# Causal attention between two expert layers: score products of two heads in 64-row tiles, mask added on TensorE, maxima of head pairs

### Which function is being tuned?

```python
def _L0_attn_ref(x, Wq, bq, Wk, bk, Wv, bv, Wm, bm):     # x (2, 1024, 128), H = 16 heads of HS = 8
    q, k, v = heads(Wq, bq), heads(Wk, bk), heads(Wv, bv)
    scores = jnp.einsum('bhqd,bhkd->bhqk', q, k) / SCALE
    causal_mask = jnp.arange(seq)[None, :] > jnp.arange(seq)[:, None]
    scores = jnp.where(causal_mask, jnp.float32(-1000000000000.0), scores)
    probs = jax.nn.softmax(scores, axis=-1)
    attn = jnp.einsum('bhqk,bhkd->bhqd', probs, v)
    return attn.transpose(0, 2, 1, 3).reshape(bs, seq, H * HS) @ Wm + bm

x = x + 0.5 * _L0_ffn_ref(_layernorm(x), ...)    # 16 experts of 64, top 2, and a shared one of 256
x = x + _L0_attn_ref(_layernorm(x), ...)
x = x + 0.5 * _L0_ffn_ref(_layernorm(x), ...)
```

### What was edited?

Six part products instead of nine are stacked (48 rows, with the two shift rows 50), so two heads fit in the 128 rows, one in each 64-row tile. A turn of the first pass computes two heads with two products on the two row tiles into two neighbouring banks; on the diagonal the mask is added by four further products (identity times mask, in two halves of 64 rows), and DVE takes a plain maximum over both banks. So there are 24 turns per group instead of 48, in two pairs of banks. `scores_t` still computes one head per product, in the order 0, 2, 1, 3, which alternates the row tiles. The stacks in DRAM are built by the stores (12 stores per chunk of 512 tokens instead of 4) and read by one load per stack and chunk instead of one for Q and three for K; both batch items have SBUF stacks of their own, so loads of the second no longer wait for groups of the first.

```diff
+PRODUCTS = [(0, 0), (0, 1), (1, 0), (1, 1), (0, 2), (2, 0)]
+GROUP = P // 2
+PAIRS = HQ // 2
-ROWS = 9 * HS
+ROWS = len(PRODUCTS) * HS
...
-OLD = 5
-TURNS = HALF0[:OLD] + ["max1"] + HALF0[OLD:] + HALF1[:2] + ["max0"] + HALF1[2:]
+HALF0 = [(0, p, i, 0) for i in range(TC) for p in range(PAIRS)]
+HALF1 = [(1, p, i, piece) for i in range(TC) for p in range(PAIRS) for piece in range(2)]
+OLD = 2
+TURNS = HALF0[:OLD] + ["max1"] + HALF0[OLD:] + HALF1[:1] + ["max0"] + HALF1[1:]
...
-O_BANK, A_BANKS, ST_BANKS = 0, (1, 2, 3, 4), (5, 6, 7)
+O_BANK, A_BANKS, ST_BANKS = 0, ((1, 2), (3, 4)), (5, 6, 7)
+EARLY_BANKS = (4, 5)
+HEADS = (0, 2, 1, 3)
...
-        Qs = sb("Qs", [P, NQ, CB, HQ, CH], BF16)
+        Qs = sb("Qs", [P, B, NQ, CB, PAIRS, CH], BF16)
...
                 sp.wait_ge(part2_ready, k + 1)
-                for n in range(NQ):
-
-                    sp.dma_start(parts[k // CB, k % CB, n, :, :, :, :, :].rearrange("s a d h t -> (d h) (s a) t"),
-                                 qp[k % 2][n * HQ * HS:(n + 1) * HQ * HS, :, :, :].rearrange("p s a t -> p (s a) t"))\
-                        .then_inc(parts_stored, 16)
+                for w in range(2):
+                    for x, product in enumerate(PRODUCTS):
+                        sp.dma_start(rows[w, k // CB, k % CB, :, :, x * HS:(x + 1) * HS, :, :]
+                                     .rearrange("n g d p t -> (n g) (d p) t"),
+                                     qp[k % 2][:, w, product[w], :]).then_inc(parts_stored, 16)
...
-                half, h, i, piece = turn
-                w = CH if half > piece else (i + 1) * P
-                pe.matmul(ps[:, bank, 0:w], Qs[:, n, half, h, i * P:(i + 1) * P], Ks[:, n, piece, h, 0:w],
-                          start=True, stop=True).then_inc(a_psum, 1)
+                half, p, i, piece = turn
+                diag = half == piece
+                w = (i + 1) * P if diag else CH
+                for g in range(2):
+                    r = g * GROUP
+                    ins = pe.matmul(ps[:, banks[g], 0:w], Qs[r:r + ROWS, b, n, half, p, i * P:(i + 1) * P],
+                                    Ks[r:r + ROWS, b, n, piece, p, 0:w], start=True, stop=not diag)
+                if diag:
+                    for x in range(2):
+                        for g in range(2):
+                            r = g * GROUP
+                            ins = pe.matmul(ps[:, banks[g], i * P + x * GROUP:w], eye2[r:r + GROUP, x, :],
+                                            mask2[r:r + GROUP, x, x * GROUP:P], start=False, stop=x == 1)
+                ins.then_inc(a_psum, 1)
...
-                pe.matmul(ps[:, st_bank(i), 0:w],
-                          Ks[:, n, j // TC, h, (j % TC) * P:(j % TC + 1) * P],
-                          Qs[:, n, cc, h, CH - w:CH], start=True, stop=True).then_inc(st_psum, 1)
+                r = slice(g * GROUP, g * GROUP + SHIFT + 2)
+                pe.matmul(ps[:, st_bank(i), 0:w], Ks[r, b, n, j // TC, p, (j % TC) * P:(j % TC + 1) * P],
+                          Qs[r, b, n, cc, p, CH - w:CH], start=True, stop=True).then_inc(st_psum, 1)
...
-                if half > piece:
-                    dve.reduce_max(dst, ps[:, bank, :], AX.X).then_inc(a_done, 1)
-                else:
-                    w = (i + 1) * P
-
-                    dve.tensor_tensor_reduce(out=ps[:, bank, 0:w], in0=ps[:, bank, 0:w], in1=mask[:, CH - w:CH], scale=1.0,
-                                             scalar=-3e38, op0=ALU.add, op1=ALU.max, accum_out=dst).then_inc(a_done, 1)
+                w = (i + 1) * P if half == piece else CH
+                dst = m2[:, N % 2, p:HQ:PAIRS, i, piece] if half else mmx[:, N % 2, 0, p:HQ:PAIRS, i]
+                dve.reduce_max(dst, ps[:, banks[0]:banks[1] + 1, 0:w], AX.X).then_inc(a_done, 1)
```

More of the change, by code:

```diff
@@ L54 @@
 EPS = 1e-5
+STORES = 2 * len(PRODUCTS)
 BIG = -1e30
-HALF0 = [(0, h, i, 0) for i in range(TC) for h in range(HQ)]
-HALF1 = [(1, h, i, p) for i in range(TC) for h in range(HQ) for p in range(2)]
-OLD = 5
-TURNS = HALF0[:OLD] + ["max1"] + HALF0[OLD:] + HALF1[:2] + ["max0"] + HALF1[2:]
+HALF0 = [(0, p, i, 0) for i in range(TC) for p in range(PAIRS)]
+HALF1 = [(1, p, i, piece) for i in range(TC) for p in range(PAIRS) for piece in range(2)]
+OLD = 2
+TURNS = HALF0[:OLD] + ["max1"] + HALF0[OLD:] + HALF1[:1] + ["max0"] + HALF1[1:]
 NTURN = len(TURNS)
@@ L87, in cost @@
     def cost(turn):
-        half, h, i, piece = (0, 0, 0, 0) if isinstance(turn, str) else turn
-        return 150 + (CH if half > piece else (i + 1) * P)
+        if isinstance(turn, str):
+            return 500
+        half, p, i, piece = turn
+        return 100 + 2 * (CH if half > piece else (i + 1) * P)
     slots = [(u, h) for u in range(NU) for h in range(HQ)]
@@ L117 @@
 EARLY_TURNS = len(EARLY_KS)
+EARLY_BANKS = (4, 5)
+HEADS = (0, 2, 1, 3)
 def early_at():
[L122 to L125, removed]
+    places = [(2, 0), (2, 1), (3, 0), (4, 0), (5, 0), (6, 0), (7, 0), (8, 0), (9, 0)]
+    return dict(zip((((NCH - 1, f), half) for f, half in places), EARLY_KS, strict=True))
 EARLY_AT = early_at()
-TWO_FROM = 2 * 3
 SECOND_Y = {(CB, 0): 0, (CB, 4): 1, (NCH - 1, 4): 2}
@@ L142, in st_bank, with banks_of @@
     return ST_BANKS[i % len(ST_BANKS)] if i < NLAST else LAST_BANKS[(i - NLAST) % len(LAST_BANKS)]
[L145 to L149, removed]
+def banks_of(a):
+    return EARLY_BANKS if a < EARLY_TURNS else A_BANKS[a % len(A_BANKS)]
 def turns_before(a):
-    if a < EARLY_TURNS:
-        return a - 1 if a > TWO_FROM else a
-    return max(EARLY_TURNS, a - len(A_BANKS) + 1)
+    return a if a < EARLY_TURNS else max(EARLY_TURNS, a - len(A_BANKS) + 1)
 def macaron(nc, x_in, w_gate, w_up, w_down, w_route, Wq, bq, Wk, bk, Wv, bv, Wm, bm, out):
@@ L190, in macaron @@
         neg_half = sb("neg_half", [P, TC])
-        mask = sb("mask", [P, CH], BF16)
+        mask = sb("mask", [P, P], BF16)
+        eye2 = sb("eye2", [P, 2, P], BF16)
+        mask2 = sb("mask2", [P, 2, P], BF16)
         st = sb("st", [P, 2, TC, 6])
@@ L215, in macaron @@
         cT = sb("cT", [P, 2, CH], BF16)
-        Qs = sb("Qs", [P, NQ, CB, HQ, CH], BF16)
-        Ks = sb("Ks", [P, NQ, CB, HQ, CH], BF16)
-        pads = sb("pads", [P - ROWS, 2, CH], BF16)
+        Qs = sb("Qs", [P, B, NQ, CB, PAIRS, CH], BF16)
+        Ks = sb("Ks", [P, B, NQ, CB, PAIRS, CH], BF16)
+        pads = sb("pads", [B * CB * NQ * 2, 2, CH], BF16)
         Vs = sb("Vs", [P, B, TB, H, VC])
@@ L245, in macaron @@
         ps = ctx.enter_context(nc.psum_tensor("ps", [P, 8, CH], F32))
-        parts = nc.dram_tensor("parts", [B, CB, NQ, 2, 3, HS, HQ, CH], BF16, kind="Internal").ap()
+        rows = nc.dram_tensor("rows", [2, B, CB, NQ, 2, GROUP, PAIRS, CH], BF16, kind="Internal").ap()
         out_v = out.rearrange("(n p) d -> p n d", p=P)
@@ L285, in macaron @@
         parts_stored = sem("parts_stored")
-        stack_loaded = [sem(f"stack_loaded{n}") for n in range(NQ)]
+        stack_loaded = [[sem(f"stack_loaded{c}{n}") for n in range(NQ)] for c in range(CB)]
+        pieces_loaded = sem("pieces_loaded")
         shift_loaded = [sem(f"shift_loaded{h}") for h in range(2)]
@@ L324, in _ @@
             sp.wait_ge(pads_done, 1)
-            for stack, value in ((Qs, 0), (Ks, 1)):
-                sp.dma_start(stack[ROWS:P, :, :, :, :].rearrange("r n c h t -> r (n c h) t"),
-                             pads[:, value, :].unsqueeze(1).broadcast_to([P - ROWS, NQ * CB * HQ, CH])).then_inc(pads_loaded, 16)
+            for w in range(2):
+                sp.dma_start(rows[w, :, :, :, :, ROWS:, :, :].rearrange("b c n g r p t -> (b c n g) (r p) t"),
+                             pads[:, w, :].unsqueeze(1).broadcast_to([B * CB * NQ * 2, PAIRS * (GROUP - ROWS), CH]))\
+                    .then_inc(pads_loaded, 16)
@@ L329, in store_parts @@
+            sp.wait_ge(sel_done, 1)
+            sp.wait_ge(mask_done, 1)
+            for src, dst in ((identb, eye2), (mask, mask2)):
+                for g in range(2):
+                    sp.dma_start(dst[g * GROUP:(g + 1) * GROUP, 0, :], src[0:GROUP, :]).then_inc(pieces_loaded, 16)
+                    sp.dma_start(dst[g * GROUP:(g + 1) * GROUP, 1, :], src[GROUP:P, :]).then_inc(pieces_loaded, 16)
             def store_parts(k):
                 sp.wait_ge(part2_ready, k + 1)
-                for n in range(NQ):
-                    sp.dma_start(parts[k // CB, k % CB, n, :, :, :, :, :].rearrange("s a d h t -> (d h) (s a) t"),
-                                 qp[k % 2][n * HQ * HS:(n + 1) * HQ * HS, :, :, :].rearrange("p s a t -> p (s a) t"))\
-                        .then_inc(parts_stored, 16)
+                for w in range(2):
+                    for x, product in enumerate(PRODUCTS):
+                        sp.dma_start(rows[w, k // CB, k % CB, :, :, x * HS:(x + 1) * HS, :, :]
+                                     .rearrange("n g d p t -> (n g) (d p) t"),
+                                     qp[k % 2][:, w, product[w], :]).then_inc(parts_stored, 16)
```

(84 more changed lines are left out.)

11 lines of the change are left out of this document (4 added, 7 removed).

### Where does the old version spend its time?

The page is one execution under the profiler, slowest core; times in us unless marked ns, Lnnn a source line. Parts: engine busy times, 40 slices in busy tenths (PEclk is TensorE's granted clock), DMA queues, the critical chain, the costliest instruction groups (busy, mean ns, idle before and its releaser), DMA issues.

```text
span 517.4 us, 8252 instructions
## 1 busy us (share of the span) xinstructions
PE 469.8 (91%) x2680; PEld 247.1 (48%) x2680; DVE 414.0 (80%) x1283; ACT 304.5 (59%) x641; POOL 180.8 (35%) x183
## 2 busy tenths in 40 slices
PE   0699889879896899999999999999998999999995
PEld 0367656646562333333333333333343776777773
DVE  4869858877868989999999998999855778697853
ACT  1545436445352677767777776877767544445443
POOL 6465434434452312111120203030321334444553
PEclk9999989999997899999999999999999999999999
DMA  8850000400612251303020200000000000001000
GB/s 252 177 115 1 1 2 0 94 14 9 160 32 61 63 152 33 96 1 94 1 93 4 72 25 3 1 2 3 2 1 1 1 1 1 0 2 42 1 21 20
DMA packets 18031, 21.38 MB, mean 41 GB/s; under 512 B 2692, under 2 KB 15428, under 8 KB 17988
## 3 DMA queue, kind: packets, MB, share of 16 engines
q1 hardware_dynamic: 17988, 20.86, 15.8%
HBM read 12.79 MB, written 4.19 MB: 33 GB/s over the span
## 4 chain that ended last, share of the span: by engine, by line
PE 61%; DVE 12%; ACT 3%; issue 2%; POOL 1%; POOLq 0%; DVEq 0%; ACTq 0%
PE ps L892 13%; PE ps L879 12%; PE ps L860 11%; PE ps L700 4%; PE ps L701 4%; PE ps L702 4%; DVE m L1186 2%; DVE ps L1190 2%; PE ps L760 2%; PE ps L744 2%; PE ps L758 2%; PE ps L757 2%; DVE pr L1102 2%; ACT pr L679 1%; DVE xn L1030 1%
## 5 line engine op out<-in xcount | busy, mean ns | idle before, releaser
L679 ACT ACTIVATE pr<-ps 128x512 f32<-128x512 f32 (+3 forms) x384 | 159.4, 496 | 55.5 <-PE ps L879 55.3
L440 POOL TENSOR_TENSOR hl<-pr,hh 128x512 fp32r<-128x512 f32 x80 | 103.1, 1291 | 110.7 <-ACT hh L531 110.5
L1190 DVE CUSTOM_DVE_ANT_0 ps<-ps,mask 128x128 f32<-128x128 f32 (+3 forms) x256 | 121.5, 500 | 6.1 <-PE ps L860 5.0
L860 PE MATMUL ps<-Ks,Qs 128*128 128x512 bf16 (+3 forms) x384 | 117.1, 334 | 8.6 <-DVE m L1186 3.9
L879 PE MATMUL ps<-Qs,Ks 128*128 128x512 bf16 (+3 forms) x384 | 114.6, 332 | 0.8
L480 POOL TENSOR_SCALAR_AFFINE_SELECT pr<-pr 128x512 f32<-128x512 f32 x64 | 42.0, 656 | 180.2 <-ACT pr L679 180.2
L1186 DVE TENSOR_REDUCE m<-ps 128x1 f32<-128x512 f32 x128 | 87.6, 684 | 14.9 <-PE ps L860 14.9
L1093 DVE TENSOR_TENSOR pr<-ps,pr 128x512 f32<-128x512 f32 x80 | 55.1, 689 | 49.3 <-ACT pr L504 43.6
L504 ACT ACTIVATE pr<-ps 128x512 f32<-128x512 f32 x80 | 47.8, 598 | 74.8 <-PE ps L702 73.6
L892 PE MATMUL ps<-pr,Vs 128*9 128x512 f32 (+3 forms) x768 | 79.9, 488 | 2.4 <-ACT pr L679 1.8
L879 PEld LDWEIGHTS ps<-Qs,Ks 128*128 128x128 bf16 x384 | 35.7, 98 | 82.9 <-ACT pr L679 68.4
(11 more groups left out here) (125 smaller groups left out, 589.4 us busy)
## 6 DMA issues: line engine op xcount, KB each, us to landing
Qs<-parts SPq DMA_DIRECT2D x16, 288.0 KB
Ks<-parts SPq DMA_DIRECT2D x48, 96.0 KB
parts<-oT SPq DMA_DIRECT2D x16, 192.0 KB, 3.3
Qs<-pads SPq DMA_DIRECT2D x1, 1792.0 KB
Ks<-pads SPq DMA_DIRECT2D x1, 1792.0 KB
out_dram<-x SPq DMA_DIRECT2D x4, 256.0 KB, 2.3
x<-in_x SPq DMA_DIRECT2D x1, 768.0 KB, 9.9
oT<-in_w_gate SPq DMA_DIRECT2D x1, 640.0 KB, 4.7
```

The source lines that it names most:

```text
L440: pool.tensor_tensor(hl[:, g % 2, :], hid_h[:, g % 2, :], hh[:, g % 2, :].bitcast(F32), ALU.subtract)\
L679: act.activation(pr[:, U % NPB, h, 0:w], ps[:, st_bank(i), 0:w], ACT.Exp).then_inc(exp_done, 1)
L860: pe.matmul(ps[:, bank, 0:w], Qs[:, n, half, h, i * P:(i + 1) * P], Ks[:, n, piece, h, 0:w], start=True, stop=True).then_inc(a_psum, 1)
L1190: dve.tensor_tensor_reduce(out=ps[:, bank, 0:w], in0=ps[:, bank, 0:w], in1=mask[:, CH - w:CH], scale=1.0, scalar=-3e38, op0=ALU.add, op1=A ...
```

### How long did it take before?

| | before |
|---|---|
| median of 3 runs | 520.65 us (519.34 to 520.72) |
| the profiled execution | 519.11 us, span 517.4 us, clock 0.987 |
| PE busy | 469.8 us (91%) |
| PE weight loads busy | 247.1 us (48%) |
| DVE busy | 414.0 us (80%) |
| ACT busy | 304.5 us (59%) |
| POOL busy | 180.8 us (35%) |

### What was predicted before the run?

PE was taken to bound attention before, DVE after, at about 24 us a group: 520.6 - 25 (seven groups) - 3 (early turns) - 1 (last group) + 2 (stores), about 494 us, range 484 to 510.

### Did it help?

New time over old: 1.005, so close to no change.

The changed kernel takes 521.88 us (median of 20 runs, 519.23 to 527.79) against 519.21 us before (20 runs). The ratio is 1.005, 95% interval 1.0031 to 1.007: slower by half a per cent, where 26 us of gain were forecast. The profiled execution took 519.95 us, span 518.2 us, granted clock 0.972; it is one of the quick ones of its kernel.

The account below looks back on a forecast made before the run.

Parts of the forecast that it names:

- PE sets the pace before the change: Attention stage: PE busy 29.57 of 30 us at full clock, DVE 27.48, ACT 22.10; a group of four heads takes 27.7 us.
- Two tiles halve the turns, DVE falls to about 23 us, PE to 20 to 25 us: Attention group: two heads side by side save PE 4 us of turns; wider maxima take DVE from 25.3 to about 23.
- The 64 mask products: Short products added on PE in each attention group, estimated at 2 to 3 us as overlapping pairs.
- The transposed scores: PE in each attention group: about 8 of 27.7 us, perhaps cut by 0 to 4 us by two heads side by side.
- So the group becomes DVE bound at about 24 us: Attention group: DVE limits instead of PE, at about 24 us; seven groups times 3.6 us give 25 us of gain.
- Stores hold the shift load back nearly 5 us, 2 of them show: Behind the last chunk: twelve stores a chunk instead of four delay the shift load nearly 5 us, costing 2 us.
- the 3 us expected from fewer and cheaper early turns: Early score turns: fewer and cheaper, estimated to gain 3 us beyond the seven groups' 25 us.
- The last group: Last attention group: estimated to gain 1 us.
- The strongest way to slower: PE-bound groups: row tiles don't overlap, mask products cost 0.10 us each, 6.4 us in each of seven, about 565 us; slower 0.09.

### Why was the prediction wrong?

The main cause of the measured outcome has two parts: a group of the attention (four heads, both passes) gained 0.53 us, from 27.65 to 27.12 us, where 3.6 us were forecast, and the start of the attention lost time where a small gain was forecast. By the traces, the first group (group 0) ended about 4.8 us later than in the kernel before (with 1.5 us reckoned for a drop of the clock that only the trace of the kernel before has) and the next group lost 0.8 us; the later groups gave back about 3 us. Most of the loss at the start is the longer queue of stores, which was forecast to cost 2 us: with both waits on the last chunk's stores taken away, the changed kernel took 515.6 us instead of 521.9, which is 3.6 us under the 519.2 us of the kernel before. Seven groups at 0.53 us would be 3.7 us. That the two agree so well is partly luck, since even then group 0 ended 2.1 us later than before; but the sign is shown: without these waits the change is a small gain, with them a small loss.

**"PE sets the pace before the change": right.** PE was busy 27.33 of a group's 27.65 us.

**"Two tiles halve the turns, DVE falls to about 23 us, PE to 20 to 25 us": right.** A group's busy times fell from 27.33 to 24.84 us on PE, the upper end of the forecast, and from 25.44 to 23.14 us on DVE. The two products of a pair run at once: the trace shows both of a 512-column pair within one 0.38 us span. The 64 mask products, forecast at 2 to 3 us, added 1.3 us to PE's busy time. The transposed scores, for which a gain of 0 to 4 us was left open, overlapped only in part, with one another or with a score turn of the other row tile: their busy time fell from 14.4 to 12.6 us, and twenty of their weight loads in a group waited for ACT to give back a bank (18 in the kernel before).

**"So the group becomes DVE bound at about 24 us": wrong, and this is the step that failed.** It took the busiest engine's time for the group's time. That came out before, where PE was full, and not after: the changed kernel has PE at 24.8, DVE at 23.1 and ACT at 21.0 us, and takes 27.12 us. Of the 3.1 us between the forecast and the measured group, 0.8 us are work (PE, not DVE, stayed the busiest engine, at 24.8 us) and 2.3 us are time in which PE waits. It waits 1.5 us of them ahead of transposed score products, for ACT, and 0.7 us ahead of score turns, for DVE. That waits and not work make the difference is shown by a run as well: with the V products moved ahead of the fourth score product, all three busy times stayed and a group took 29.8 us.

Why it waits is read from the program and the chain, and no run deepened a ring to test it. PE issues in order and writes to two small rings of banks: three banks between score products and exponentials, two pairs of banks between turns and maxima. In the kernel before, PE's own work filled the chain of waits; now exponentials hold 4.7 us of a group's chain (0.3 before) and maxima of 1.24 us, which a turn behind them must sit out, 2.5 us (1.6 before).

**No single wait is the new bound.** Without the mask products a group at full clock fell by 0.46 us only, with PE 1.3 us less busy; they are not what ate the gain. With the V products done in two halves, so that exponentials leave the chain in units of 512 columns, these units took the same 2.4 us with nothing but PE in their chain, and maxima rose to 22% of the group's chain. Set against the same split in the kernel before (a group 0.97 us dearer, here 0.19), I estimate the handoff to ACT at about 0.8 of the 2.3 us that PE idles. What deeper rings would give was not tried: all eight banks are in use. The Trainium skill says the same in general terms (TensorEngine Tiling (Array Packing), section Performance Considerations): tiling makes TensorE faster but not the emptying of PSUM, which may then limit. The trace agrees, with the addition that here the emptying engines are not full either (23.1 and 21.0 of 27.1 us); the wait is for a bank, not for an engine's capacity.

**"Stores hold the shift load back nearly 5 us, 2 of them show": the delay was about right (issued at 182.16 instead of 178.00 us, 5.7 us later with the clock reckoned in), its price mis-sized.** Taking both waits on these stores away was worth 6.3 us, of which the traces place 4.0. The queue had two consumers, the shift rows and the copy of the first output into the memory of the parts. Loading the shift rows first gained nothing (522.9 us), since the copy then waited 2.88 us for the stores. And the clock fell with the pauses: PE stood still for 2.2 us up to 185.6 us and was at half clock for 10.2 us from 185.2 us on, and again for 3.4 us in the next group, which took 28.43 instead of 27.12 us. How the 6.3 us divide into waiting and clock is not separated, nor is the 2.1 us by which group 0 still ended late without these waits.

**The clock was not in the prediction at all.** A half-clock stretch of 6.8 us costs a group 2.4 us. In two runs with less work in the groups the clock fell further: without the mask products half clock grew from 27 to 58 us of the span and the kernel to 530.3 us; with the turns cut to 64 columns, which takes work from PE and from DVE, PE ran at 1.2 GHz for 259 us and the kernel took 579.9 us. The Trainium skill names the mechanism (TensorE: Matmul & The Clock Gate, Part 1): the throttled state is the default, and activity releases it. These two runs agree. That less work on PE always lowers the clock is not shown: without the two waits on the stores, with the same work, most runs had a clock of 0.981 to 0.984 against at most 0.972. The changed kernel stays at 1.00 in five of its seven groups with score turns, but its runs spread by 1% with the clock, from 519.2 to 524.5 us, with granted clocks of 0.972 to 0.968 among the quickest and 0.957 to 0.960 among those over 524 us.

**Smaller terms.** Of the 3 us expected from fewer and cheaper early turns nothing showed: the first exponential came at 173.02 instead of 174.06 us, but the trace of the kernel before was 1.5 us late by the drop of the clock at 70 us. The last group gained 0.2 instead of 1 us. The strongest way to slower that was named, row tiles that don't overlap and mask products at full price on a full PE, did not come about: the tiles overlap, and leaving the mask products out freed under 0.5 us a group. The slower outcome came by another way.

### What carries over to other kernels?

The busiest engine's time is a floor for a stage, not its forecast (here 24.8 against 27.1 us): once it is relieved, follow the rings of banks between in-order engines, count how deep each is against the longest block of work between two visits, and expect waits that were hidden to appear. Ask for each transfer queue that a change makes longer who all its consumers are; lifting one wait shows nothing if the next one ends on the same transfer. Before subtracting times of two traces, compare their clocks ahead of the change; one drop had shifted everything here by 1.5 us. And before taking work from TensorE in a stage that will then wait more, put a number on a clock drop (here 2.4 us for each 6.8 us at half clock).

### What did the runs show of the hardware that was not expected?

Less work in the groups came with a slower kernel twice: 530.3 us with the mask products left out (two runs) and 579.9 us with narrow turns (one run), against 521.9 us, at a granted clock of 0.943 and 0.763 against 0.972 in the profiled executions. A plain maximum over two banks is cheap: 1.23 us for 1,024 columns against 0.69 us for 512. The same busy times on all engines went with a group of 27.1 or 29.8 us, by the order of PE's products alone. A store of 128 KB from 128 partitions held SP for 0.6 us, about as long as one of 192 KB from 32 partitions (0.58 us), so three times as many stores meant over three times the time on the issuing queue: 8.05 us a chunk instead of 2.33.
